# A decoder layer on eight cores: the S4D convolution by spectra of 128 half-step frequencies, inside the scan iterations

**Trace summary.** One profiled execution on the slowest core, in us unless ns is written; L12 is line 12 of the kernel. 1 busy time (PEld: TensorE's weight loads), 2 busy tenths in 40 slices (PEclk: granted clock), 3 DMA queues, 4 the chain that ended last, 5 costly groups with the idle time before them and its releaser, 6 DMA issues. The chain is left out here.

```text
span 1183.0 us, 15461 instructions; the slowest of 8 cores (1155.4 to 1183.0 us)
## 1 busy us (share of the span) xinstructions
PE 881.0 (74%) x5112; PEld 619.3 (52%) x5112; DVE 771.8 (65%) x1876; ACT 592.6 (50%) x1153; POOL 533.3 (45%) x536
## 2 busy tenths in 40 slices
PE   1653988779996799876995877445565869999984
PEld 0212775666665667555884765233332536565653
DVE  4876755777888886979779883662123255566764
ACT  3384587976979667987786662221101021212210
POOL 0045567697765777766896762000002022221210
PEclk9775998899978899978998788557766969999997
DMA  7004134142331243311542217996740010010000
GB/s 169 0 27 120 37 94 88 38 113 60 99 78 37 68 103 89 88 48 43 120 105 70 54 32 156 158 180 174 149 106 14 0 32 1 1 50 1 18 1 36
DMA packets 57840, 84.46 MB, mean 71 GB/s; under 512 B 5851, under 2 KB 40220, under 8 KB 56992
## 3 DMA queue, kind: packets, MB, share of 16 engines
q1 hardware_dynamic: 57182, 81.96, 29.9%
q10 hardware_dynamic: 578, 1.51, 0.5%
HBM read 72.97 MB, written 10.49 MB: 71 GB/s over the span
## 5 line engine op out<-in xcount | busy, mean ns | idle before, releaser
L1423 POOL TENSOR_TENSOR arena<-arena 128x512 f32<-128x512 f32 x256 | 323.4, 1277 | 150.8 <-DVE arena L1334 148.2
L1334 DVE TENSOR_TENSOR_SCAN arena<-arena,psum 128x512 f32<-128x512 f32 x256 | 298.7, 1205 | 91.4 <-ACT arena L1187 60.3
L995 PE MATMUL psum<-arena 128*128 128x128 f32 x1024 | 179.1, 303 | 78.2 <-DVE arena L1334 55.9
L995 PEld LDWEIGHTS psum<-arena 128*128 128x128 f32 x1024 | 132.8, 156 | 124.4 <-issue 54.4
L1187 ACT ACTIVATE arena<-arena 128x508 f32<-128x508 f32 x256 | 174.8, 712 | 0.1
L1016 PE MATMUL psum<-arena 128*128 128x128 f32 x1024 | 170.4, 295 | 0.0
L1176 ACT ACTIVATE arena<-arena 128x256 f32<-128x256 f32 x384 | 166.1, 498 | 0.0
L1016 PEld LDWEIGHTS psum<-arena 128*128 128x128 f32 x1024 | 136.1, 155 | 0.8 <-issue 0.5
L1977 POOL TENSOR_TENSOR arena<-arena 128x1024 f32<-128x1024 f32 x4 | 9.4, 2346 | 156.0 <-DVE arena L1867 156.0
L1430 POOL TENSOR_TENSOR arena<-arena 128x256 f32<-128x256 f32 x128 | 79.4, 621 | 0.0
L1968 POOL TENSOR_SCALAR arena<-arena 128x4 f32<-128x4 f32 x20 | 4.9, 245 | 139.0 <-DVE arena L1829 139.0
(11 more groups left out here) (213 smaller groups left out, 1502.4 us busy)
## 6 DMA issues: line engine op xcount, KB each, us to landing
arena<-bc_scratch SPq DMA_DIRECT2D x64, 512.0 KB, 5.1
arena<-kernel_scratch SPq DMA_DIRECT2D x16, 1024.0 KB, 20.9
arena<-in_xT_dram SPq DMA_DIRECT2D x4, 512.0 KB, 5.2
bc_scratch<-arena SPq DMA_DIRECT2D x8, 256.0 KB
arena<-in_x_dram SPq DMA_DIRECT2D x4, 512.0 KB, 9.0
x_scratch<-arena SPq DMA_DIRECT2D x4, 512.0 KB, 3.5
arena<-in_w_dram SPq DMA_DIRECT2D x2, 1024.0 KB
arena<-x_scratch SPq DMA_DIRECT2D x4, 512.0 KB, 8.0
```

Of the source, the lines that this page charges most:

```text
L995: mm = pe.transpose(bx_slot(i, u)[:, b * L:(b + 1) * L], su[:, at, b, u % 2], ident)
L1334: dve.tensor_tensor_scan(ring[:, slot(i, u)], decays[:, (i * C * NS + u) % DECAYS], bx_slot(i, u), 0.0, ALU.mult, ALU.add).then_inc(S["sca ...
L1423: pool.tensor_tensor(h, h, Cb[:, rows_of(i, u) % PAIRS, state(u) % 2], ALU.mult).then_inc(S["hc"], 1)
```

**Starting point.**

| what | value |
|---|---|
| time, median of 3 runs | 1180.32 us (1176.67 to 1204.37) |
| the profiled execution's own time | 1184.75 us |
| its span, slowest core (all cores) | 1183.0 us (1155.4 to 1183.0) |
| PE, PEld busy | 881.0, 619.3 us |
| DVE, ACT, POOL busy | 771.8, 592.6, 533.3 us |
| DMA moved | 84.46 MB, of it 16 loads of 1024 KB of Toeplitz matrices |
| mean granted TensorE clock of that core | 0.850 of full speed |

**Computes.**

```python
x = layernorm(x_text, g_norm_in, b_norm_in)                 # x_text: after the Mamba block
scale_in, shift_in = split(c_t @ W_film_in + b_film_in)     # c_t: top-32 attention over the context
x = x * (1.0 + mod_gate * scale_in) + mod_gate * shift_in   # "film"
K = 2.0 * einsum('dn,dnl->dl', dC, exp(dtA[:, :, None] * arange(L))).real    # 256 kernels of 128 taps
y = irfft(rfft(x, n=2 * L, axis=1) * rfft(K, n=2 * L).T[None], n=2 * L, axis=1)[:, :L]
y = y + x * D_skip                                          # a causal convolution along the tokens
y = y * (1.0 + mod_gate * scale_out) + mod_gate * shift_out # ... FFN, norm, next block
```

**Change tried.** The convolution is computed by a transform on 128 odd half-step frequencies, written as matrix products over the tokens. Per pair of sequences there are three products of 128x128 by 128x512 (`ca`, `cb`, `cc`), three multiplications by the spectra of the taps on DVE out of PSUM, three accumulated products back (`iv`), and one copy on ACT; two pairs make a block. For block b this work is placed in scan iteration b+2 (`OLD`), that of the last two blocks after the scans. The tables of sines are made in iteration 0, the spectra of the taps in iteration 1. The convolution at the head of the second pass, its Toeplitz loads and the stored zeros are taken out. The scan's ring has 10 slots for 12, the loads of C three buffers for four, the scaled inputs three for four; the order tables of all engines are written anew.

```diff
-RING = 12
+RING = 10
-PAIRS = 4
-SCALED = 4
+PAIRS = 3
+SCALED = 3
 ...
+XIN_AT = 7
 ...
-SCAN_COLS = (2 * SCALED + 2 * PAIRS + RING + DECAYS) * T
+SCAN_ROWS = 2 * SCALED + 2 * PAIRS + RING + DECAYS
+CONV_ROWS = 6
+SCAN_COLS = (SCAN_ROWS + CONV_ROWS) * T
+TABLES_AT = (46, 52, 54)
+SPECTRUM_AT = dict(pe=(3, 8), act=(5,), dve=(10,))
 ...
+OLD = [s + str(o) for o in range(2) for s in ("ca", "cb", "cc", "iv")]
 ...
+def block_of(name, it):
+
+    if name in FRONT:
+        return it + 1
+    return it - 2 if name in OLD else it - 1
 ...
-        sp.dma_start(self.kr_d[q * self.QD:(q + 1) * self.QD, 0:L].rearrange("d (k j) -> k d j", j=16),
-                     self.taps[q % 2].rearrange("p (d j) -> p d j", j=16)).then_inc(self.sh.taps_st[q % 2], 16)
+        sp.dma_start(self.kr_d.rearrange("(k j) d -> k j d", j=16)[:, :, q * self.QD:(q + 1) * self.QD],
+                     self.taps[q % 2].rearrange("p (j d) -> p j d", j=16)).then_inc(self.sh.taps_st[q % 2], 16)
 ...
+        self.forward, self.inverse = ([tab[:, w, k] for k in (1, 0, 2)] for w in range(2))
 ...
+    def angles(self, dve):
+        sines, cosines = self.sines, self.cosines
+        dve.wait_ge(self.counted, 2)
+        dve.tensor_scalar(self.per_token, self.place, 1.0 / (2 * L), None, ALU.mult)
+        self.link(dve, dve.tensor_scalar(self.per_wave, self.place, 0.5, 1.0 / (2 * L), ALU.add, ALU.mult))
+        dve.tensor_scalar(sines[:, 0], self.at, 0.5, self.per_token, ALU.add, ALU.mult)
+        self.link(dve, dve.tensor_scalar(sines[:, 1], self.at, self.per_wave, None, ALU.mult))
+        self.link(dve, dve.tensor_scalar(cosines, sines, self.HALF_TURN, None, ALU.add))
+        self.link(dve, dve.tensor_scalar(self.turns, self.waves, self.MAGIC, -self.MAGIC, ALU.add, ALU.add))
+        self.link(dve, dve.tensor_tensor(self.waves, self.waves, self.turns, ALU.subtract))
 ...
+    def sine(self, act):
+        act.wait_ge(self.linked, 5)
+        act.activation(self.waves, self.waves, ACT.Sin, scale=self.TWO_PI).then_inc(self.sined, 1)
+
+    def scale(self, dve):
+        dve.wait_ge(self.sined, 1)
+        self.link(dve, dve.tensor_scalar(self.waves[:, 1], self.waves[:, 1], 1.0 / L, None, ALU.mult))
+        dve.tensor_tensor(self.sums, self.sines, self.cosines, ALU.add).then_inc(self.scaled, 1)
 ...
+    def load(self, sp):
+        for stored in self.sh.taps_st:
+            sp.wait_ge(stored, 16 * Setup.QS // 2)
+        sp.wait_ge(self.linked, 5)
+        sp.dma_start(self.taps, self.kr_d).then_inc(self.taps_ld, 16)
+
+    def transform(self, pe, part):
+
+        if part == 0:
+            pe.wait_ge(self.taps_ld, 16)
+            pe.wait_ge(self.scaled, 1)
+            pe.matmul(self.bank[:, 0:D], self.forward[0], self.taps, start=True, stop=True)
+            pe.matmul(self.bank[:, D:2 * D], self.forward[2], self.taps, start=True, stop=True).then_inc(self.mm, 1)
+        else:
+            pe.wait_ge(self.spec_a, 2)
+            pe.matmul(self.bank[:, 0:D], self.forward[1], self.taps, start=True, stop=True).then_inc(self.mm, 1)
+
+    def copy(self, act):
+        act.wait_ge(self.mm, 1)
+        act.copy(self.spec[0], self.bank[:, 0:D]).then_inc(self.spec_a, 1)
+        act.mul(self.spec[2], self.bank[:, D:2 * D], -1.0).then_inc(self.spec_a, 1)
+
+    def subtract(self, dve):
+        dve.wait_ge(self.mm, 2)
+        dve.wait_ge(self.spec_a, 2)
+        dve.tensor_tensor(self.spec[1], self.bank[:, 0:D], self.spec[0], ALU.subtract).then_inc(self.spec_v, 1)
 ...
-        def which_steps(front, back):
-            return (FRONT if front else []) + (BACK if back else [])
+        def which_steps(it):
+            return (FRONT if it + 1 < NB else []) + (BACK if 0 < it <= NB else []) + (OLD if 2 <= it else [])
 ...
             def store_xin(i):
-                need(sp, "film", i, G)
+                need(sp, "ycv", i, 2)
                 sp.dma_start(xin_d[:, bass.ts(i, G), :], xn).then_inc(S["st_xin"], 16)
 ...
                         store_rest(i - 2)
+                    if v == 1 and i == 1:
+                        spectrum.load(sp)
+                    if v == XIN_AT and older:
                         store_xin(i - 2)
 ...
             store_rest(NB - 2)
+            load_back(NB - 1)
             store_xin(NB - 2)
-            load_back(NB - 1)
 
             need(sp, "nsum", NB - 1, C * NS)
             need(sp, "yg", NB - 2, C)
-            for stored in sh.taps_st:
-                sp.wait_ge(stored, 16 * setup.QS // 2)
             sp.wait_ge(S["st_xin"], (NB - 1) * PER["st_xin"])
             sp.dma_start(sh.x2[:, 0:(NB - 1) * G], xin_d[:, 0:(NB - 1) * G]).then_inc(sh.x_ld, 16)
-            for k in range(REV):
-                load_toeplitz(sp, kr_d, sh, k)
             store_x1(NB - 1)
 ...
+                elif name[:2] in ("ca", "cb", "cc"):
+                    o, k = int(name[-1]), "abc".index(name[1])
+                    ps = bank(name)
+                    need(pe, "film", i, 2 * o + 2)
+                    if i == 0 and name == "ca0":
+                        pe.wait_ge(spectrum.scaled, 1)
+                    tokens = (xn if i < NB - 1 else sh.x2[:, i * G:(i + 1) * G])[:, 2 * o:2 * o + 2]
+                    pe.matmul(ps, spectrum.forward[(2, 0, 1)[k]], tokens.rearrange("p b d -> p (b d)"), start=True,
+                              stop=True).then_inc(S["cv_mm"], 1)
+                elif name[:2] == "iv":
+                    o = int(name[-1])
+                    ps = bank(name)
+                    for k in range(3):
+                        need(pe, "cv_pr", i, 3 * o + k + 1)
+                        mm = pe.matmul(ps, spectrum.inverse[(2, 1, 0)[k]], spectrum.m[k], start=k == 0, stop=k == 2)
+                    mm.then_inc(S["iv_mm"], 1)
 ...
+                    if i == 1 and u in SPECTRUM_AT["pe"]:
+                        spectrum.transform(pe, SPECTRUM_AT["pe"].index(u))
 ...
-            for s in [s for s in PE_AT if s in BACK]:
-                step(s, NB - 1, 1, NB, [False])
+            for it in (NB, NB + 1):
+                for s in [s for s in PE_AT if s in which_steps(it)]:
+                    step(s, it)
 ...
+                elif name[:2] == "iv":
+                    need(act, "iv_mm", i, c + 1)
+                    tokens = (xn if i < NB - 1 else sh.x2[:, i * G:(i + 1) * G])[:, 2 * c:2 * c + 2]
+                    act.copy(tokens.rearrange("p b d -> p (b d)"), tile_ps(name)).then_inc(S["ycv"], 1)
 ...
+                elif name[:2] in ("ca", "cb", "cc"):
+                    k = "abc".index(name[1])
+                    need(dve, "cv_mm", i, 3 * c + k + 1)
+                    if c:
+                        need(dve, "iv_mm", i, 1)
+                    else:
+                        need(dve, "iv_mm", i - 1, 2)
+                        dve.wait_ge(spectrum.spec_v, 1)
+                    pairs = [v.rearrange("p (b d) -> p b d", b=2) for v in (spectrum.m[k], tile_ps(name))]
+                    dve.tensor_tensor(pairs[0], pairs[1], spectrum.spec[k][:, None, :].to_broadcast([P, 2, D]),
+                                      ALU.mult).then_inc(S["cv_pr"], 1)
 ...
-def load_toeplitz(eng, kr_d, sh, g):
-
-    row = kr_d[g * GD:(g + 1) * GD, :]
-    src = bass.AP(row.tensor, row.offset, [[1, P], [2 * L, GD], [1, L]])
-    eng.dma_start(sh.rev[g % REV], src).then_inc(sh.t_ld[g % REV], 16)
 ...
-        cv = Carve(arena, sh.fronts_end)
-        yT = [cv.f32(4 * L).rearrange("p (q t) -> p q t", q=4) for _ in range(4)]
+
+        cv = Carve(arena, sh.fronts_end + G * D)
 ...
-        def rows_out(eng, copy, g, me):
-
-            eng.wait_ge(conv_mm, g + 1)
-            if g >= 4:
-                eng.wait_ge(conv_tr, g - 3)
-            copy(yT[g % 4], psum[:, g % 4].rearrange("p (q t) -> p q t", q=4)[:, :, ::-1]).then_inc(row_out[me], 1)
-
-        def columns_out(eng, copy, g, me):
-
-            eng.wait_ge(conv_tr, g + 1)
-            copy(sh.x2[:, :, g * GD:(g + 1) * GD].rearrange("p b d -> p d b"),
-                 psum[:, 4 + g % 4].rearrange("p (d b) -> p d b", d=GD)[:, :, 0:B]).then_inc(col_out[me], 1)
-
-        def read_convolved(eng, copy, odd):
-
 ...
-            for g in range(REV, GROUPS):
-                sp.wait_ge(conv_mm, g - REV + 1)
-                load_toeplitz(sp, kr_d, sh, g)
 ...
-            def convolve(g):
-                pe.wait_ge(sh.t_ld[g % REV], 16 * (g // REV + 1))
-                if g >= 4:
-                    pe.wait_ge(row_out[g % 2], g // 2 - 1)
-                for n in range(GD):
-                    q, j = n // JD, n % JD
-                    kept = sh.x2[:, :, g * GD + n]
-                    mm = pe.matmul(psum[TILE * j:TILE * j + B, g % 4, q * L:(q + 1) * L], kept,
-                                   sh.rev[g % REV][:, n], start=True, stop=True)
-                mm.then_inc(conv_mm, 1)
-
-            def turn(g):
-                pe.wait_ge(row_out[g % 2], g // 2 + 1)
-                if g >= 4:
-                    pe.wait_ge(col_out[(g - 3) % 2], (g - 4) // 2 + 1)
```

(107 more changed lines are left out.)

110 lines of the change are left out of this document (44 added, 66 removed).

**Effect.** The kernel now needs 3.7% less time.

The kernel after takes 1138.7 us (median of 4 runs, 1133.76 to 1197.5) against 1181.64 us for the kernel before on the same chips. The ratio is 0.9625, with a 95% interval from 0.9585 to 0.9665: 3.3 to 4.2% faster. The profiled execution took 1133.76 us; its slowest core spans 1132.0 us, and the eight cores lie between 1128.2 and 1132.0 us, where they lay between 1155.4 and 1183.0 us. DMA moves 67.61 MB for 84.46.

What follows compares the result with a forecast made beforehand. Bounds: the convolution running alone at the second pass's head, and DVE's in-order queue in the scan iterations. Removing 62 us, less 14, 4, 10 and 6, saves 28 us off 1180: 1152 us, range 1130 to 1180.

Steps and rivals of the forecast that it cites:

- the sum: Whole kernel: 62 us removed, less 14, 4, 10 and 6 us coming back, saves 28 us off 1180.
- the 62 us: Head of the second pass: first convolution products at 814.9 us to first film-out product at 877.0, all removed by the change.
- a scratch load: Start of the second pass: its first scratch load, hidden by the convolution before, must now be waited for, 6 us.
- 42.6 us of Toeplitz loads in the chain: Head of the second pass: the chain of waits stands 42.6 us on Toeplitz loads, within the 62 us removed.
- The convolution of the last block: Block 3, alone behind the last film: nine unhidden products at 0.69 us, a DVE product, last copy and waits, 10 us.
- The 4 us between the last scan and the last film step: After the scans: block 2's convolution is mixed into a chain of dependent steps, costing 4 us.
- the step that failed: Scan iterations: new work lengthens them by 14 us, 5.5 in each of iterations 2 and 3 plus 3 in the first two.
- tables and spectra: First two scan iterations: making tables and spectra adds 3 us.
- PE's part: Scan iterations: 12 products per block at about 0.69 us, 8.2 us of PE, taken as hidden.
- DVE's part: Scan iterations: six DVE products per block at about 0.74 us, 4.4 us, taken as lengthening the iteration.
- a risk: Scans: if PE and DVE add up and new order with fewer buffers delays all four iterations, 54 us, ending at 1192.
- the smaller rings: Scans: smaller rings cost nothing, since step u is scanned with sums at u-4, so 10 slots suffice.

**Why the prediction was right, and where it missed.**

The forecast was 1152 us, with 28 us saved; the kernel takes 1138.7 and saves 43. The range held and the direction was right. The main cause of the gain is that the convolution left the head of the second pass: from the last film step to the first product of the film out the median core took 69.6 us before and takes 20.3 after. That is 49 us, where the median core's span fell by 46; the other stretches nearly cancel. The forecast missed in the scans: the new order of the steps gave about 18 us there that the sum did not hold, and the spectral steps took about 16 where 11 were forecast. That the sum came as near as it did is in part luck. Without the order, which was worth 12.5 us of a core's span where the convolution was left out, the gain would have been about 30 us (an estimate, 43 less 12.5); in it a removal and steps that were both priced too low offset each other.

**What went away.** The forecast took out the 62 us from the first product of the old convolution to the film out, and put back 6 for a scratch load that it had covered: 56. With the convolution and its loads left out and nothing else changed, the stretch from the last film step fell from 69.6 to 8.6 us on the median core, by 61, and from 74.7 to 8.8 on the slowest core, which the forecast had read, by 66. The term was 5 to 10 us too small, mainly because it began too late. On that slowest core the last film step ended at 802.8 us and the first product of the second pass came at 814.9; in between the kernel waited as well, at the end of the first pass, for a store that stood behind the loads. The SP queue's wait there (L836), and what the line of that store says of its landing:

```profile
SPq L836 <- DMA xa_scratch<-arena: 14.8, 1, 14.8
```

```profile
DMA to landing us min/median/max: 2.5/2.6/17.7
```

The last of four stores landed after 17.7 us, the median after 2.6; with the convolution and its Toeplitz loads left out none on that core took more than 2.5 us. The Trainium skill, "DMA: Bandwidth & Descriptors", section "Queues, rings and completion order", says that on each DMA engine descriptors are consumed in ring order; the trace agrees, since the store, asked for at 794.5 us behind the weights, which stood behind the nine Toeplitz loads, landed at 812.2. The scratch load that is now open costs 4.9 to 6.3 us in the chains, as forecast.

Of the removed stretch, 31 us were the seven late loads: with those left out and all products kept it took 38.5 us. The rest was mostly products and transposes in turn, 1.6 us for each of 16 groups. The forecast read 42.6 us of Toeplitz loads in the chain; they are there, but leaving out the late loads saved only half of what leaving out the stage saved.

**What came back behind the scans.** The convolution of the last block was put at 10 us and costs 12: 20.3 us with it, 8.6 in the kernel without any convolution. The 4 us between the last scan and the last film step were forecast for the spectra of block 2 and measured as 4.5, but for another reason: with the new order alone and no spectra the same stretch is 94.3 us against 90.1 before and 94.6 after. The spectra of block 2 cost nothing that shows there; the order does.

**What came back in the scans: the step that failed.** The forecast added 14 us, 5.5 for each of the two iterations with spectral steps and 3 for tables and spectra, on the ground that DVE's queue bounds an iteration and PE's part is hidden. The scans became 4.5 us shorter. Two things are wrong in this, one of size and one of kind:

- The steps cost more than DVE's time. With those of blocks 0 and 1 left out, iterations 2 and 3 fell from 164.7 and 137.5 us to 153.2 and 130.9, by 18 us in all on one core (15 to 17 of the whole scans on four cores), where 11 were forecast. DVE's busy time fell by only 4.2 us in each, PE's by 10.7 and 9.6. The forecast had DVE's part right (4.4 us) and PE's too low (8.2 us), since it took a product for one matrix instruction of 0.69 us, and it is two, together 0.8 to 0.9 us of busy time. PE's part was not hidden: in iteration 2, DVE's waits that ended with PE were 13.8 us with the steps and 4.6 without. The 3 us for tables and spectra do not show: on the same core iterations 0 and 1 take 290.4 us with them and 293.9 with the new order alone.
- The new order gives that back, and the forecast treated the order only as a risk. The kernel before with the new tables alone has 581.3 us of scans for 598.7 on the median core, with the same DVE work; on the cores whose clock was 0.856 or more it has 576.3 to 579.6, where three kernels in the old order have 593.5 to 600.2. The scan's waits for decays and transposed inputs fell from 81.5 to 64.5 us on one core. The kernel as a whole keeps less of these 18 us, since 4 are lost behind the scans and the first scan starts 2 to 3 later. With the Toeplitz loads in place the new order alone is timed at 0.9945 of the kernel before (0.9886 to 1.0003), which shows no gain; without the convolution, cores with a clock of 0.855 or more span 1102.5 us in the new order and 1115.0 in the old (medians), with no overlap.

In numbers for the scans: about 18 us down by the order, and about 16 up by the spectral steps (on cores 0 to 3, 575.8 to 577.9 us without those of blocks 0 and 1, 592.6 to 595.0 with them). The measured 4.5 us are what is left between the two, and no more than cores of one execution differ by; the forecast had the second of these and not the first. With the small rings and the spectra left out of iterations 2 and 3, these iterations take 153.2 and 130.9 us on core 0, with the large rings and the new order 153.3 and 130.8: that the smaller rings would cost nothing was right there.

**What stays open.** The second pass takes 309.7 us after and 305.7 before, with the same work and order of its film, norm and FFN blocks; the granted clock is 0.92 for 0.95 and 0.94 for 0.98 in its two busiest stretches of 80 us, and in the kernel without spectra in the scans the same code took 305.6 us. So the 4 us are read as the lower clock of this one trace, which was not isolated. Nor was the start: the first scan starts 2.4 us earlier after the change, but 3 us later with the new order alone. Which part of the change wins those 5 us was not tried, nor what takes iteration 0 from the 136.2 to 138.8 us of the new order alone to 133.1 to 135.9, nor which of the moved steps makes the new order better.

**What to carry to other kernels.**

A stage that runs alone between two passes is worth its whole length once its work fits elsewhere, and that length starts at the last useful instruction ahead of it (on the slowest core here 12 us earlier than its first product, of which some 4 stayed), not where its own work begins. Work that is woven into a busy loop is not priced by its time on the engine that looks like the bound: price it on every engine that feeds that one, and count instructions, not products. When a change also rewrites the order of the loop, run the new order alone on the old work; here its gain in the scans was as large as what the new work cost them.

**What the runs showed of the hardware.**

The bulk loads of this kernel differ by a factor of 1.8 at the same busy share. Windows of the kernel before on its slowest core: Toeplitz loads, then weights (length, busy us and instructions of PE, PEld, DVE, ACT, POOL, then granted clock, DMA share, GB/s):

```profile
735.00:775.00 40.00, 20.52 (x56) 12.29 (x56) 27.04 (x164) 11.24 (x34) 1.87 (x5) 0.51 0.96 153
790.00:802.00 12.00, 10.99 (x32) 6.20 (x32) 3.10 (x7) 1.17 (x2) 0.00 (x0) 0.84 0.96 282
```

Both are loads of which most ask for half a megabyte or more, and the engines are 0.96 busy in both, yet one moves 153 GB/s and the other 282. The Toeplitz loads go in rows of 128 values, 512 bytes: in their window 6.12 MB came in 12036 packets. Around the weights (790 to 816 us) 6.13 MB came in 2028. Whether the short rows make the difference, or that these rows overlap and each starts 4 bytes behind the last, was not tried. The Trainium skill, "DMA: Bandwidth & Descriptors", section "Bandwidth", gives 341 GB/s for a load of 1 MB that GpSimd issues with one core at work, and asks for transfers of that size. The weights, issued by SyncE with eight cores at work, come nearer to it; the Toeplitz loads of 1 MB do not.

The eight cores differed by 28 us before and by 4 after. The stretch that held the Toeplitz loads took 54.2 to 74.7 us on the eight cores and accounts for most of it; in the kernel without the convolution it took 8.4 to 10.1. Since the metric is the slowest core, removing a stage whose length varies from core to core also took away that spread.
